# One block with point-to-point waits in place of three blocks, and activation tables loaded ahead

## The chip, the cores and the metric

The kernel runs on the 8 cores of one Trainium2 chip (two dies of four cores). Each core has a matrix engine (PE, with its weight loads PEld), a vector engine (DVE), a scalar engine (ACT), a general engine (POOL) and a sequencer that issues transfers (SP). The cores run the same program on different tokens and exchange nothing. The metric is device microseconds of the slowest core. The median of three runs of the kernel before is 686.98 us.

## What is computed

One macaron layer on 4 sequences of 2048 tokens of 512 numbers, 16 heads of 32:

```
x = x + 0.5 * ffn(layernorm(x))            # int8 weights, each row of x quantised by its own maximum
x = x + attention(layernorm(x))            # rope on q and k, softmax over 2048 keys, Wo, biases
x = x + 0.5 * ffn(layernorm(x))            # the same ffn again
```

## The kernel before, in words

A core owns 1024 tokens (half of a sequence) as queries and needs all 2048 tokens of its sequence as keys and values. Its program is three functions, each with its own block of five instruction streams. At the end of a block every engine waits for every other (lines 1219 and 1227 of the profile are these joins), and a semaphore lives for one block only.

- `feed_forward_and_projections` (p1): for 16 tiles of 128 tokens, the first layer norm, the quantised feed forward, the second layer norm and the projections to q, k and v. Square roots of the variances run on ACT (L68, L549). The q and k rows go through DRAM (`scratch_q`, `scratch_k`) and come back head by head. At its end it has taken the maxima of 22 slots ahead, 16 of head 0 and `AHEAD` = 6 of head 1: a slot is two score matmuls of 512 columns (`max_scores`, L172) and one DVE maximum over 1024 columns (`maximum`, L215). Two pairs of PSUM banks take turns (`scores_bank`). PE's last work is value projections (L649) with these score matmuls between them. ACT's last work is `wo_hi` (L570), POOL's is `wo_lo` (L614), and SP's is four small transfers that put minus the maximum of head 0 into two more rows beside its q rows (L211, semaphore `m_row`).
- `attention` (p2): a head has 16 key tiles, worked off in 8 pairs. For a pair PE makes four matmuls for the exponentials (`exp_scores`, L975, 98 rows: 96 of q and k parts and the two of the maximum), two slots of scores for the next head's maxima (L172), and the products of the pair before with v (L983). ACT takes the exponentials (L917) from three PSUM banks in turn, DVE the maxima (L215), POOL adds up exponentials (L950) so that PE needs few matmuls for the sums (L991). POOL first sets the rows of ones of two k buffers (L179), SP loads the rows of heads 2 and 3. The last head has products with Wo beside it (L1007, L1067), copies of attention rows on ACT (L921, L923), and their low parts on DVE (L876, L885) and POOL (L958).
- `output_and_feed_forward` (p3): for 8 tiles, the rest of the products with Wo (L1181), the residual (L1120), layer norm with a square root on ACT (L68), quantisation (L96), transposes (L103), the second feed forward (L118), and the stores.

The order on each engine is written out by hand; an engine takes its instructions in that order and waits at semaphores. A set of functions for ACT is loaded by an instruction of its own, put ahead of the first activation that needs it: Sqrt at the start (L532), Exp as the first instruction of p2 (L889, a dummy activation), Sqrt again at the first square root of p3 (L68).

Of the kernel before, what the change touches and what calls it, by code (L numbers as in the profile page):

```python
# [8 lines left out]

# [15 lines left out]
P = 128  # L25
E = 512
KC = E // P
H = 16
# [14 lines left out]
def memory(nc, ctx, phase):  # L43
# [95 lines left out]
AHEAD = 6  # L139

# [118 lines left out]
def feed_forward_and_projections(nc, d, keep, ctx):  # L259
    T, S, M = memory(nc, ctx, "p1_")  # L260
# [42 lines left out]
    unit, evac = S("unit_done"), S("unit_evacuated")  # L303
# [4 lines left out]
    a_done, a_used, nm_done = S("max_scores_done"), S("max_scores_used"), S("minus_max_done")  # L308
    m_split, m_turn, m_row = S("minus_max_split"), S("minus_max_turned"), S("minus_max_rows_loaded")
    wo_loaded, bo_loaded, k_ones = S("wo_loaded"), S("o_bias_loaded"), S("k_rows_of_ones_ready")  # L310
    wo_hi_done, wo_split = S("wo_hi_done"), S("wo_split")
# [25 lines left out]
    def scores_bank(n):  # L337
        return p_f[:] if n % 2 == 0 else p_tq[:]
# [4 lines left out]
    block = ctx.enter_context(nc.Block())  # L343

    @block.sync
    def _(sp):
# [67 lines left out]
        sp.wait_ge(bo_loaded, 16)  # L414
        sp.wait_ge(m_row, 16 * N_ROWS)

    @block.vector
    def _(dve):
# [103 lines left out]
        dve.wait_ge(a_used, SLOTS + AHEAD)  # L522

    @block.scalar
    def _(act):
# [46 lines left out]
    @block.gpsimd  # L572
    def _(pool):
# [43 lines left out]
    @block.tensor  # L617
    def _(pe):
# [58 lines left out]

# [23 lines left out]
def attention(nc, d, keep, ctx):  # L702

    T, S, M = memory(nc, ctx, "p2_")
# [30 lines left out]
    ones = T("ones", [P, HD], F32)  # L736
# [9 lines left out]
    x1o_done, exp_table = S("x1_plus_o_bias_done"), S("exp_of_identity_done")  # L746
    ready, k_ones = S("ones_ready"), S("k_rows_of_ones_ready")
    qk_loaded = [S(f"qk_loaded{u}") for u in range(U)]
    a_done, a_used = S("max_scores_done"), S("max_scores_used")
    nm_done, m_split, m_turn = S("minus_max_done"), S("minus_max_split"), S("minus_max_turned")  # L750
    m_row = S("minus_max_rows_loaded")
# [5 lines left out]
    wo_last_loaded = S("wo_of_last_head_loaded")  # L757
    o_hi_done, o_lo_done, last_hi_done = S("o_hi_done"), S("o_lo_done"), S("o_of_last_head_hi_done")
    last_lo_done, wo_term = S("o_of_last_head_lo_done"), S("wo_term_done")
# [29 lines left out]
    block = ctx.enter_context(nc.Block())  # L789

    @block.sync
    def _(sp):
        def load_max_rows(h):
            load_rows_of_minus_max(sp, h - 1, qa[h % U], m_turned, m_turn, m_row)
# [26 lines left out]
        sp.wait_ge(wo_last_loaded, 16 * 2 * 4)  # L821

    @block.vector
    def _(dve):
        dve.memset(ones[:], 1.0).then_inc(ready, 1)  # L825

        def next_maximum(h, r):
            dve.wait_ge(a_done, SLOTS * (h - 1) + r + 1 - AHEAD)
# [25 lines left out]
        for h in range(H):  # L854
            for j in range(PAIRS):
# [7 lines left out]
                if j == MAX_PAIR and h + 1 < H:  # L863
                    dve.wait_ge(a_used, SLOTS * (h + 1) - AHEAD)
                    minus_maximum(dve, h + 1, nm, mx, nm_done)
                if j == TURN_PAIR and h + 1 < H:
                    turn_minus_maximum(dve, h, m_parts, m_turned, m_split, m_turn, m_row)
# [19 lines left out]
    @block.scalar  # L887
    def _(act):
        act.activation(o_out[:, 0:1], keep["id_f"][:, 0:1], ACT.Exp).then_inc(exp_table, 1)  # L889
# [403 lines left out]
```

## Time and profile before

| what | value |
|---|---|
| median of 3 runs | 686.98 us (686.77 to 689.13) |
| the profiled execution | 686.12 us |
| span of its slowest core (core 3), first to last instruction | 683.6 us |
| spans of the eight cores | 678.9 to 683.6 us |
| PE busy | 632.9 us (93%) |
| POOL busy | 529.3 us (77%) |
| DVE busy | 498.0 us (73%) |
| ACT busy | 374.4 us (55%) |

The time is that of the slowest core, so a gain counts only if it reaches every core that is near 683.6. The shares are means over three stages with different limits; what the change touches is the joins near 190 us and 638 us, so the profile is read there, in order of time. The difference between 686.12 and 683.6 is start and end around the span.

### The profile page before, as it was taken

To read this page: it belongs to the slowest core of one execution; us is meant where nothing else is said; L and a number is where in the kernel's file an instruction comes from. 1 tells how busy PE (TensorE), PEld (TensorE's weight loads), DVE (VectorE), ACT (ScalarE), POOL (GpSimd) and SP (SyncE) were. 2 spreads that over 40 slices of the span, in tenths; PEclk is the share of its full clock that TensorE was granted. 3 is DMA by queue.
4 is the path that set the end of the run, shared out by engine and by line. 5 is a ranking of instruction groups with operands and counts; after the bars stand their busy time and mean duration, and the time that the engine had idled before them with its cause. 6 is when DMAs were issued, how large, how long until landed. Compare 5 with 4: busy or idle time off the path is not lost. (4 is left out here: it accounts for less than half of the span.)

```text
span 683.5 us, 15463 instructions; the slowest of 8 cores (678.9 to 683.6 us)
## 1 busy us (share of the span) xinstructions
PE 632.9 (93%) x4680; PEld 404.6 (59%) x4680; DVE 498.0 (73%) x689; ACT 374.4 (55%) x701; POOL 529.3 (77%) x311
## 2 busy tenths in 40 slices
PE   0689999989989999999999999999999999898874
PEld 0367777767856665665666565566656566465631
DVE  3987678638968678778787777777787877375674
ACT  2564343421167667666666676676666767753222
POOL 1967768927579999999999999898898898901245
PEclk9999999999999999999999999999999999998995
DMA  8910324374661220320311303303203000000012
GB/s 244 297 49 0 118 80 159 153 201 148 192 151 47 47 70 10 79 71 10 75 48 37 71 15 73 71 10 80 65 16 71 10 10 2 9 9 9 1 47 78
DMA packets 24335, 50.09 MB, mean 73 GB/s; under 512 B 4960, under 2 KB 7520, under 8 KB 22816
## 3 DMA queue, kind: packets, MB, share of 16 engines
q1 hardware_dynamic: 24256, 49.11, 25.8%
q8 instruction: 41, 0.67, 0.4%
q14 instruction: 38, 0.31, 0.2%
HBM read 31.79 MB, written 14.68 MB: 68 GB/s over the span
## 5 line engine op out<-in xcount | busy, mean ns | idle before, releaser
L917 ACT ACTIVATE p_exponentials<-banks 128x512 f32<-128x512 f32 x512 | 277.3, 595 | 126.6 <-PE banks L975 126.1
L215 DVE TENSOR_REDUCE maxima<-banks 128x1 f32<-128x1024 f32 x234 | 276.1, 1217 | 91.5 <-PE banks L172 91.5
L950 POOL TENSOR_TENSOR p_exp_sums<-p_exp_sums,p_exponentials 128x1024 f32<-128x1024 f32 x120 | 283.4, 2390 | 0.9 <-ACT p_exponentials L917 0.2
L983 PE MATMUL banks<-p_exponentials,v 128*32 128x256 f32 x2048 | 137.7, 387 | 0.0
L983 PEld LDWEIGHTS banks<-p_exponentials,v 128*32 128x32 f32 x2048 | 53.8, 109 | 68.2 <-issue 46.3
L975 PE MATMUL banks<-rows_of_head 98*128 98x512 f32 x256 | 87.7, 424 | 2.4 <-DVE p_ones L825 2.4
L975 PE MATMUL banks<-p_q_rows,p_k_rows 98*128 98x512 f32 x256 | 88.0, 425 | 1.8 <-ACT p_exponentials L917 1.8
L950 POOL TENSOR_TENSOR p_exp_sums<-p_exponentials 128x1024 f32<-128x1024 f32 x30 | 70.8, 2382 | 23.1 <-ACT p_exponentials L917 23.1
L172 PE MATMUL banks<-p_k_rows,p_q_rows 96*128 96x512 f32 x256 | 69.8, 394 | 0.0
L975 PEld LDWEIGHTS banks<-p_q_rows,p_k_rows 98*128 98x128 f32 x256 | 43.8, 191 | 35.8 <-issue 30.6
L975 PEld LDWEIGHTS banks<-rows_of_head 98*128 98x128 f32 x256 | 43.8, 190 | 34.4 <-issue 29.0
L172 PE MATMUL banks<-rows_of_head 96*128 96x512 f32 x212 | 58.8, 399 | 0.0
L172 PEld LDWEIGHTS banks<-p_k_rows,p_q_rows 96*128 96x128 f32 x256 | 48.3, 189 | 11.3
L172 PEld LDWEIGHTS banks<-rows_of_head 96*128 96x128 f32 x212 | 40.5, 191 | 9.7 <-issue 0.3
L436 DVE SCALAR_TENSOR_TENSOR p_rope_products<-p_ps_unit,p_qk_bias,p_cos_sin_cos 128x1024 f32<-128x1024 f32 x24 | 30.6, 1276 | 19.3 <-PE p_ps_unit L649 16.1
L589 POOL TENSOR_TENSOR p_rotated_then_lo<-p_rotated_then_lo,p_rotated_hi 128x1024 f32<-128x1024 f32 x12 | 28.7, 2393 | 11.9 <-ACT p_rotated_hi L529 11.8
L595 POOL TENSOR_TENSOR p_rotated_then_lo<-p_rope_products 128x512 f32<-128x512 f32 x12 | 15.5, 1295 | 18.7 <-DVE p_rope_products L436 18.7
L529 ACT ACTIVATE p_rotated_hi<-p_rotated_then_lo 128x1024 fp32r<-128x1024 f32 x12 | 12.7, 1055 | 31.5 <-POOL p_rotated_then_lo L596 31.5
L991 PE MATMUL banks<-p_exponentials,p_ones 128*32 128x256 f32 x496 | 29.7, 379 | 0.0
L649 PE MATMUL p_ps_unit<-p_x_normed_T_hi,wqk_hi 128*128 128x512 f32 x96 | 28.4, 418 | 0.0
L852 DVE RECIPROCAL p_one_over_sum<-p_sum 128x128 f32<-128x128 f32 x30 | 28.3, 944 | 0.0
L103 PE MATMUL p_ps_xqT<-identity_f,p_x_normed 128*128 128x128 f32 x64 | 12.4, 329 | 17.0 <-ACT p_x_normed L96 17.0
(132 smaller groups left out, 821.7 us busy)
## 6 DMA issues: line engine op xcount, KB each, us to landing
p_k_rows<-scratch_k SPq DMA_DIRECT2D x24, 256.0 KB, 4.5
rows_of_head<-scratch_k SPq DMA_DIRECT2D x21, 256.0 KB, 4.5
scratch_k<-p_rotated_hi SPq DMA_DIRECT2D x8, 512.0 KB, 3.0
scratch_k<-p_rotated_then_lo SPq DMA_DIRECT2D x8, 512.0 KB, 4.0
p_cos_sin_cos<-in_rope SPq DMA_DIRECT2D x4, 768.0 KB, 9.9
rows_of_head<-scratch_q SPq DMA_DIRECT2D x24, 128.0 KB, 4.6
p_q_rows<-scratch_q SPq DMA_DIRECT2D x24, 128.0 KB, 4.7
x<-in_x SPq DMA_DIRECT2D x8, 256.0 KB, 12.2
```

Source lines behind the costliest of these rows:

```text
L172: mm = pe.matmul(out[:, c, :], q_rows[0:ROWS, r // 2 * P:(r // 2 + 1) * P], k_rows[0:ROWS, (2 * (r % 2) + c) * 512:(2 * (r % 2) + c + 1) * ...
L215: dve.tensor_reduce(mx[:, h % 2, r // 2, r % 2:r % 2 + 1], scores, AX.XY, ALU.max).then_inc(used, 1)
L436: dve.scalar_tensor_tensor(prod[:, half], src, bqk[:, j // 2, col:col + 1], rope[:, m % 2, half:half + 2], ALU.add, ALU.mult).then_inc(eva ...
L589: pool.tensor_tensor(rr[:, r % 2], rr[:, r % 2], rh[:, r % 2], ALU.subtract).then_inc(rope_lo, 1)
L595: pool.tensor_tensor(rr[:, r % 2, 0], prod[:, 0, 0], prod[:, 1, 0], ALU.subtract).then_inc(roped, 1)
L649: mm = pe.matmul(p_u[:, k % 2, :], lhs, rhs, start=(i == 0), stop=(i == len(terms) - 1))
L852: dve.reciprocal(rden[:, cols], den[:, cols]).then_inc(inverted, 1)
L917: act.activation(ex[:, kt % RING, c * 512:(c + 1) * 512], p_b[:, half % E_BANKS, :], ACT.Exp, scale=SCALE).then_inc(exp_done, 1)
L950: pool.tensor_tensor(dst, first, ex[:, k % RING, :], ALU.add).then_inc(added, 1)
L975: pe.matmul(p_b[:, half % E_BANKS, :], ka[h % U][0:ROWS + 2, kt * P:(kt + 1) * P], qa[h % U][0:ROWS + 2, c * 512:(c + 1) * 512], start=Tru ...
L983: mm = pe.matmul(p_o[c * HD:(c + 1) * HD, :], v_all[:, kt, h * HD:(h + 1) * HD], ex[:, kt % RING, c * QC:(c + 1) * QC], start=(kt == 0), s ...
L991: mm = pe.matmul(p_d[c * HD:(c + 1) * HD, :], ones[:], src[:, c * QC:(c + 1) * QC], start=start, stop=stop, skip_group_check=True)
```

## The change

All five streams of the three functions are put one behind the other in a single block. Each function now returns its five streams; `program` calls them in turn:

```diff
+def memory(nc, ctx, whole, phase):
-            lambda name: ctx.enter_context(nc.semaphore(phase + name)),
+            lambda name: whole.enter_context(nc.semaphore(phase + name)),
...
-        for phase in (attention, output_and_feed_forward):
-            with ExitStack() as ctx:
-                phase(nc, d, keep, ctx)
+        with ExitStack() as ctx:
+            second = attention(nc, d, keep, ctx, whole)
+        with ExitStack() as ctx:
+            third = output_and_feed_forward(nc, d, keep, ctx, whole)
+        block = whole.enter_context(nc.Block())
+
+        @block.sync
+        def _(sp):
+            first.sync(sp)
+            second.sync(sp)
+            third.sync(sp)
...
```

The semaphores that cross a boundary are shared, so counts of p2 go on from those of p1 (`a_used`, `a_done`, `nm_done`, `m_split`, `m_turn`, `m_row`, `k_ones`). Where p2 touches space or banks of p1 there is a wait:

```diff
     def scores_bank(n):
-        return p_f[:] if n % 2 == 0 else p_tq[:]
+        return p_tq[:] if n % 2 == 0 else p_f[:]
...
+        sp.wait_ge(evac, len(ORDER))
         for h in range(FIRST, U - 1):
             load_rows(sp, d, h, qa[h % U], ka[h % U], qk_loaded[h % U])
 
+        sp.wait_ge(wo_split, 1)
...
+        pool.wait_ge(evac, len(ORDER))
         for u in range(FIRST, U):
             set_k_ones(pool, ka[u], k_ones)
...
             if kt == 0 and c == 0:
-                wait(pe, m_row, 16 * N_ROWS * h)
+                pe.wait_ge(m_row, 16 * N_ROWS * (h + 1))
...
-            wait(pe, a_used, SLOTS * (h - 1) + r - 1 - AHEAD)
+            wait(pe, a_used, SLOTS * h + r - 1)
...
-        pe.wait_ge(ready, 1)
+        pe.wait_ge(evac, len(ORDER) - 1)
...
+                if PAIRS * h + j == 1:
+                    pe.wait_ge(evac, len(ORDER))
+                    pe.wait_ge(keep["ones_ready"], 1)
```

`evac` counts evacuated projection units (40 in all, so `len(ORDER)` is 40). The joins' own waits go: p1's ends on DVE (`a_used`) and SP (`bo_loaded`, `m_row`), p2's on SP. In p3, PE waits for the last rows of Wo and of the last head before its first product, and DVE for `x1o_done`:

```diff
                     dve.wait_ge(wo_done, ga + 1)
+                    dve.wait_ge(keep["x1o_done"], ga + 1)
...
+            if t == 0:
+                pe.wait_ge(keep["wo_last_loaded"], 16 * 2 * 4)
+                pe.wait_ge(keep["last_lo_done"], 2)
```

The tables: the dummy Exp writes a tile of its own and directly follows `wo_hi`, and a dummy Sqrt follows the last exponential. The matrix of ones is set at the start of p1.

```diff
-        act.activation(o_out[:, 0:1], keep["id_f"][:, 0:1], ACT.Exp).then_inc(exp_table, 1)
+        act.activation(keep["table"][:, 0:1], keep["id_f"][:, 0:1], ACT.Exp)
...
+        act.activation(keep["table"][:, 0:1], keep["id_f"][:, 0:1], ACT.Sqrt)
         act.wait_ge(o_stored, 16 * N_STORES * (H - 1))
         for half in range(2):
             act.activation(last_block(o_hi, half), last_block(oT, half), ACT.Copy).then_inc(o_hi_done, 1)
...
+        dve.memset(keep["ones"][:], 1.0).then_inc(keep["ones_ready"], 1)
```

PE where p1 ends and p2 begins, before (the two branches are the end of one block and the start of the next, `release` is the join; `rows_of_head_43` are head 0's rows, `_45` head 1's):

```order
L649 MATMUL p_ps_unit<-p_wv_hi,p_x_normed_T_lo 128x512 x4
L172 MATMUL p_ps_xqT<-rows_of_head_45 128x512 [waits p1_max_scores_used]
L172 MATMUL p_ps_xqT<-rows_of_head_45 128x512
L1219 UNCONDITIONAL_BRANCH
L961 UNCONDITIONAL_BRANCH [waits barrier_Pool_Activation_PE_DVE_SP_release]
L975 MATMUL banks<-rows_of_head_43 128x512 [waits p2_ones_ready]
L975 MATMUL banks<-rows_of_head_43 128x512
L172 MATMUL banks<-rows_of_head_45 128x512 x4
L975 MATMUL banks<-rows_of_head_43 128x512
```

The same place now:

```order
L643 MATMUL p_ps_unit<-p_wv_hi,p_x_normed_T_lo 128x512 x4
L177 MATMUL p_ps_ffn_then_scores<-rows_of_head_45 128x512 [waits a_used]
L177 MATMUL p_ps_ffn_then_scores<-rows_of_head_45 128x512
L964 MATMUL banks<-rows_of_head_43 128x512 [waits evac,k_ones,m_row]
L964 MATMUL banks<-rows_of_head_43 128x512
L177 MATMUL banks<-rows_of_head_45 128x512 [waits a_used]
L177 MATMUL banks<-rows_of_head_45 128x512
L177 MATMUL banks<-rows_of_head_45 128x512 [waits a_used]
L177 MATMUL banks<-rows_of_head_45 128x512
L964 MATMUL banks<-rows_of_head_43 128x512
```

The order of matmuls is as it was; the join is gone, the first exponential's scores wait for three named things, and the first four maximum scores of p2 now each wait for a DVE maximum of p1 (`a_used`) that the join stood for.

ACT around the last exponentials, before:

```order
L917 ACTIVATE p_exponentials<-banks 128x512 [waits p2_exp_scores_done]
L921 ACTIVATE attention_out_T_hi<-attention_out_T 96x512 [waits p2_o_stored]
L921 ACTIVATE attention_out_T_hi<-attention_out_T 96x512
L923 ACTIVATE o_last_hi<-p_o_out 128x256 [waits p2_o_normalised]
L1227 UNCONDITIONAL_BRANCH
L1143 UNCONDITIONAL_BRANCH [waits barrier_Pool_Activation_PE_DVE_SP_release]
L68 ACTIVATE p_statistics<-p_statistics 128x1 [waits p3_norm_statistics] x2
```

And now (`table_warmed` is the dummy Sqrt's output):

```order
L904 ACTIVATE p_exponentials<-banks 128x512 [waits p2_exp_scores_done]
L906 ACTIVATE table_warmed<-identity_f 128x1
L909 ACTIVATE attention_out_T_hi<-attention_out_T 96x512 [waits p2_o_stored]
L909 ACTIVATE attention_out_T_hi<-attention_out_T 96x512
L911 ACTIVATE o_last_hi<-p_o_out 128x256 [waits p2_o_normalised]
L72 ACTIVATE p_statistics<-p_statistics 128x1 [waits p3_norm_statistics] x2
L100 ACTIVATE p_x_normed<-p_x_normed,p_statistics 128x512 [waits p3_norm_scale_step]
```

The dummy Sqrt, and the table load that it calls for, stand ahead of the two copies of the last block of attention rows; in p3 the first square root needs no load any more.

## Rows read from the trace of the kernel before

**Rows 1.** Spans of the cores and mean granted clock: three of the eight.

```profile
core 2: 683.5 us, clock 0.979
core 3: 683.6 us, clock 0.979
...
core 6: 678.9 us, clock 0.984
```

**Rows 2.** Timeline of core 3 at the first join: start us, us, engine line instruction [idle before].

```profile
188.18 0.63 PE L172 MATMUL p_ps_xqT<-rows_of_head 96*128 96x512 f32 x2
...
189.28 1.22 DVE L215 TENSOR_REDUCE maxima<-p_ps_xqT 128x1 f32<-128x1024 f32 x1
...
190.86 1.28 ACT L889 ACT_TABLE_LOAD   x1 [7.32 <-PEq L1219]
...
191.16 1.18 PE L975 MATMUL banks<-rows_of_head 98*128 98x512 f32 x2 [2.36 <-DVE p_ones L825]
...
193.30 2.35 DVE L215 TENSOR_REDUCE maxima<-banks 128x1 f32<-128x1024 f32 x2 [2.29 <-PE banks L172]
...
203.94 0.72 PE L975 MATMUL banks<-rows_of_head 98*128 98x512 f32 x2
```

**Rows 3.** Core 3 by microsecond: from:to length, busy by engine, PE clock, DMA.

```profile
191.00:192.00 1.00, 0.84 (x2) 0.78 (x3) 0.02 (x1) 1.00 (x1) 1.00 (x1) 0.59 0.00 0
...
201.00:202.00 1.00, 1.00 (x5) 0.80 (x4) 0.00 (x0) 0.67 (x2) 0.91 (x1) 0.79 0.97 262
```

**Rows 4.** Timeline of core 6 behind the first join.

```profile
191.57 2.36 DVE L215 TENSOR_REDUCE maxima<-banks 128x1 f32<-128x1024 f32 x2 [1.44 <-PE banks L172]
...
194.68 4.73 POOL L950 TENSOR_TENSOR p_exp_sums<-p_exponentials 128x1024 f32<-128x1024 f32 x2 [1.16 <-ACT p_exponentials L917]
...
199.22 0.73 PE L975 MATMUL banks<-rows_of_head 98*128 98x512 f32 x2
```

**Rows 5.** Stretches behind the join, first row core 2, second core 6.

```profile
194.00:196.00 2.00, 1.94 (x8) 1.16 (x7) 1.29 (x3) 1.84 (x4) 0.17 (x1) 0.85 0.92 205
...
192.00:194.00 2.00, 1.96 (x6) 0.88 (x5) 1.93 (x2) 1.97 (x5) 1.52 (x1) 1.00 1.10 254
```

**Rows 6.** SP's waits, core 3, 180 to 195 us: total us, times, longest.

```profile
SPq L1219 <- PEq L1219: 3.1, 1, 3.1
SPq L415 <- DMA rows_of_head<-minus_max_parts_turned: 0.8, 1, 0.8
```

**Rows 7.** Timeline of core 3, POOL at the first join.

```profile
184.43 4.61 POOL L614 TENSOR_TENSOR wo_lo<-wo_raw,wo_hi 128x2048 fp32r<-128x2048 f32 x1 [1.36 <-DMA scratch_k<-p_rotated_then_lo]
...
190.85 3.54 POOL L179 MEMSET p_k_rows<- 2x2048 f32 x2 [1.82 <-POOLq L1219]
```

**Rows 8.** Timeline of core 3 at the second join.

```profile
637.56 0.39 PE L1067 MATMUL banks<-wo_hi,attention_out_T_lo 96*128 96x512 f32 x1
...
638.27 0.46 PE L1181 MATMUL banks<-wo_last_hi,o_last_hi 32*128 32x512 f32 x1 [0.32 <-PEq L1227]
...
641.16 1.28 ACT L68 ACT_TABLE_LOAD   x1 [5.97 <-DVE p_statistics L1130]
...
642.45 0.21 ACT L68 ACTIVATE p_statistics<-p_statistics 128x1 f32<-128x1 f32 x1
...
646.68 0.63 PE L103 MATMUL banks<-identity_f,p_x_normed 128*128 128x128 f32 x4 [2.38 <-ACT p_x_normed L96]
```

**Rows 9.** Timeline of core 3, end of the last head.

```profile
629.50 1.15 ACT L921 ACTIVATE attention_out_T_hi<-attention_out_T 96x512 fp32r<-96x512 f32 x2
...
630.23 0.69 DVE L876 TENSOR_TENSOR attention_out_T_lo<-attention_out_T,attention_out_T_hi 96x512 fp32r<-96x512 f32 x1 [0.97 <-ACT attention_out_T_hi L921]
...
634.36 0.40 PE L1067 MATMUL banks<-wo_hi,attention_out_T_hi 96*128 96x512 f32 x1
```

**Rows 10.** Core 2 by 4 us, in the last head and behind the second join.

```profile
616.00:620.00 4.00, 1.78 (x6) 1.23 (x5) 3.50 (x4) 1.09 (x2) 0.68 (x1) 0.73 0.13 32
...
644.00:648.00 4.00, 3.06 (x10) 2.60 (x11) 3.88 (x13) 2.24 (x4) 1.45 (x1) 0.65 0.00 0
```

More of the change, by code:

```diff
@@ L10 @@
+from collections import namedtuple
 from contextlib import ExitStack
@@ L139 @@
 AHEAD = 6
+MAXIMA_SIGNALS = ("a_done", "a_used", "nm_done", "m_split", "m_turn", "m_row")
 def rows_in_scratch(scratch):
@@ L302, in feed_forward_and_projections @@
     hi_done, lo_done = S("yT_hi_done"), S("yT_lo_done")
-    unit, evac = S("unit_done"), S("unit_evacuated")
+    unit = S("unit_done")
     roped, rope_hi, rope_lo = S("rope_done"), S("rope_hi_done"), S("rope_lo_done")
@@ L307, in feed_forward_and_projections @@
     rows_loaded, late_rows_loaded = [S(f"qk_loaded{h}") for h in range(2)], S("k_second_half_loaded0")
[L308 to L311, printed above, removed]
+    a_done, a_used, nm_done, m_split, m_turn, m_row = (keep[n] for n in MAXIMA_SIGNALS)
+    bo_loaded, k_ones, wo_split, evac = (keep[n] for n in ("bo_loaded", "k_ones", "wo_split", "evac"))
+    wo_loaded, wo_hi_done = S("wo_loaded"), S("wo_hi_done")
     STEPS = STEPS1
@@ L521, in _, with scalar @@
                 dve.tensor_copy(wf[:], w_int).then_inc(ready, 1)
-        dve.wait_ge(a_used, SLOTS + AHEAD)
-    @block.scalar
-    def _(act):
+    def scalar(act):
         def rope_hi_part(r):
@@ L735, in attention @@
     acc = T("exp_sums", [P, 2, 2, OWN], F32)
-    ones = T("ones", [P, HD], F32)
+    ones = keep["ones"]
     m_parts, m_turned = keep["m_parts"], keep["m_turned"]
@@ L744, in attention @@
     p_o, p_d = banks[:, 7, 0:QC], banks[:, 7, QC:2 * QC]
-    x1o_done, exp_table = S("x1_plus_o_bias_done"), S("exp_of_identity_done")
-    ready, k_ones = S("ones_ready"), S("k_rows_of_ones_ready")
+    x1o_done, wo_last_loaded, last_hi_done, last_lo_done = (
+        keep[n] for n in ("x1o_done", "wo_last_loaded", "last_hi_done", "last_lo_done"))
+    bo_loaded, k_ones, wo_split, evac = (keep[n] for n in ("bo_loaded", "k_ones", "wo_split", "evac"))
     qk_loaded = [S(f"qk_loaded{u}") for u in range(U)]
-    a_done, a_used = S("max_scores_done"), S("max_scores_used")
-    nm_done, m_split, m_turn = S("minus_max_done"), S("minus_max_split"), S("minus_max_turned")
-    m_row = S("minus_max_rows_loaded")
+    a_done, a_used, nm_done, m_split, m_turn, m_row = (keep[n] for n in MAXIMA_SIGNALS)
     b_done, exp_done, pv_done = S("exp_scores_done"), S("exp_done"), S("tile_done")
@@ L820, in _, with vector @@
         sp.wait_ge(o_stored, 16 * N_STORES * (H - 1))
[L821 to L825, printed above, removed]
+    def vector(dve):
         def next_maximum(h, r):
-            dve.wait_ge(a_done, SLOTS * (h - 1) + r + 1 - AHEAD)
+            dve.wait_ge(a_done, SLOTS * h + r + 1)
             maximum(dve, h, r, p_a[:, r % 2], mx, a_used)
@@ L863, in _ @@
                 if j == MAX_PAIR and h + 1 < H:
-                    dve.wait_ge(a_used, SLOTS * (h + 1) - AHEAD)
+                    dve.wait_ge(a_used, SLOTS * (h + 2))
                     minus_maximum(dve, h + 1, nm, mx, nm_done)
                 if j == TURN_PAIR and h + 1 < H:
-                    turn_minus_maximum(dve, h, m_parts, m_turned, m_split, m_turn, m_row)
+                    turn_minus_maximum(dve, h + 1, m_parts, m_turned, m_split, m_turn, m_row)
                 if h == H - 1:
@@ L997, in early_term @@
             if g == 0 and i == 0:
-                pe.wait_ge(a_used, SLOTS * (H - 1) - AHEAD)
+                pe.wait_ge(a_used, SLOTS * H)
+                pe.wait_ge(wo_split, 1)
                 pe.wait_ge(o_hi_done, KC - 1)
@@ L1141, in _, with scalar @@
                     work()
-    @block.scalar
-    def _(act):
+    def scalar(act):
         for t in range(STEPS):
@@ L1196, in program @@
             "m_turned": T("minus_max_parts_turned", [P, SQUARE], F32),
+            "ones": T("ones", [P, HD], F32), "table": T("table_warmed", [P, 8], F32),
         }
+        for name in (*MAXIMA_SIGNALS, "evac", "bo_loaded", "k_ones", "wo_split", "ones_ready", "x1o_done",
+                     "wo_last_loaded", "last_hi_done", "last_lo_done"):
+            keep[name] = whole.enter_context(nc.semaphore(name))
         at = nc.sbuf_base
@@ L1219, in program @@
         with ExitStack() as ctx:
-            feed_forward_and_projections(nc, d, keep, ctx)
+            first = feed_forward_and_projections(nc, d, keep, ctx, whole)
         T("space_of_wo_hi_and_lo", [P, 2, KC, E], F32R)
@@ L1225, in program, with _ @@
         keep["banks"] = whole.enter_context(nc.psum_tensor("banks", [P, N3, E], F32))
-        for phase in (attention, output_and_feed_forward):
-            with ExitStack() as ctx:
-                phase(nc, d, keep, ctx)
+        with ExitStack() as ctx:
[8 more added lines that the diff above has]
+            third.sync(sp)
+        @block.vector
+        def _(dve):
+            first.vector(dve)
+            second.vector(dve)
+            third.vector(dve)
+        @block.scalar
+        def _(act):
+            first.scalar(act)
+            second.scalar(act)
+            third.scalar(act)
+        @block.gpsimd
+        def _(pool):
+            first.gpsimd(pool)
+            second.gpsimd(pool)
+            third.gpsimd(pool)
+        @block.tensor
+        def _(pe):
+            first.tensor(pe)
+            second.tensor(pe)
+            third.tensor(pe)
 def head_columns():
```

76 lines of the change are left out of this document (31 added, 45 removed).

## The prediction

> **What bounds the kernel now.** The cores' spans come first [rows 1]: the time is the slowest core's, core 3 at 683.6, and core 6 runs the same program in 678.9. So the reader has two executions of the same joins to set side by side. The timeline at the first join comes next [rows 2]. PE starts its last matmul of p1 about 188.4 (the second of two from 188.18, which run 0.63) and ends at 188.81; it starts p2 at 191.16, after 2.36 us without work; the releaser named is a memset behind the join, not data. What held the join was DVE: its last maximum of p1 runs 189.28 to 190.50. Then the windows [rows 3]: on core 3 the granted clock is 0.59 in the microsecond in which PE starts again and comes back only in 201 to 202 (0.79); between these it is the lower level, 1.2 GHz (0.59 and 0.79 as means of 1.0 and 0.5 put the fall at 191.2 and the rise at 201.4). On core 6 it stays at 1.00, on core 2 it is back around 195 [rows 5]. Last comes the second join [rows 8], where PE's gap is short but a table load of 1.28 us lies on the way to the first square root.
>
> From its first maximum of p2 on, a core's way through the first three pairs can be measured: core 3 takes 193.30 to 203.94, 10.64 us, to the start of its fourth pair [rows 2], core 6 takes 191.57 to 199.22, 7.65 us [rows 4]. The work is the same, the clock differs, so the clock's fall costs core 3 2.99 us there. Such a delay is not won back later: at the fourth pair core 6 leads by 4.72, and its span is 4.7 shorter [rows 1, 2, 4]. PE is then filled from pair to pair, so a shift at the start of p2 reaches the end.
>
> **First join, the part without the clock.** The three things that PE now waits for are there when it ends p1. The rows of the maximum: SP waited 0.8 for them and then 3.1 at the join [rows 6], which let everyone go about 190.86, so they had landed about 187.7, before 188.81. The rows of ones of heads 0 and 1 are set by POOL before `wo_lo`, which starts at 184.43 [rows 7]. `evac` of 39 is of a unit before the last, evacuated before DVE's last maxima. So PE goes on with the first two exponential scores at about 188.65. Then the new waits on `a_used` act: the first slot of maximum scores needs the maximum before DVE's last, the second slot the last one, at 190.50. PE issues four matmuls at 0.24 from 188.65, to 189.6, so it stands some 0.9 us, and DVE is late next: it goes from one maximum to the next without a break. Its first maximum of p2 moves from 193.30 to 190.50, which is **2.80 us**. Behind the waiting PE stand the scores of the second key tile, and ACT waits for those; core 6's 7.65 already holds DVE's pace in these pairs, so nothing more is charged.
>
> **First join, the clock.** With the join PE has 2.36 us empty before the fall; without it the longest stop is about 0.9, and full work lies before it. No row of before shows that case. The nearest are the two outcomes of the 2.36 gap: 10.64 from DVE's first maximum (core 3) or 7.65 (core 6). As the gap shrinks to less than half, I take core 6's: **2.99 us** more, fourth pair at 190.50 + 7.65 = 198.15 instead of 203.94. Both ends stay in the range; below 7.65 I allow 0.4, an estimate, since core 6's first exponentials still stood behind a load of 1.28 like that of core 3 [rows 2].
>
> **What is moved to hide there.** The Exp load leaves 190.86 and stands behind `wo_hi`, in the 7.32 us in which ACT idled [rows 2]: nothing. `ones` is set at the start of p1, where DVE has nothing to do before its first tile: nothing. POOL ends `wo_lo` at 189.04 [rows 7], waits for the last evacuation (before DVE's maximum of 189.28 [rows 2]), and sets the rows of ones in 3.54: to 192.9. Its first addition comes 3.11 behind DVE's first maximum on core 6 [rows 4], so is due at 193.6: covered by 0.7. Were that cover gone, ACT would wait when it comes round to a tile that POOL has not added. SP's loads of heads 2 and 3 move ahead as well; they are wanted a head later. The wait for `wo_split` stands behind six transfers on SP, and `wo_lo` ends before they are issued.
>
> **Second join.** The last product of p2 starts at 637.56. One product lasts 0.39 [rows 8] and two 0.63 [rows 2], so they follow each other every 0.24, and p3's first could start at 637.80 instead of 638.27: **0.47 us** goes with the join. The new waits of PE there hold nothing: on the last head's low part (see below) and on transfers issued early in p2. The Sqrt load of **1.28 us** leaves the way from statistics to square root to transposes: the square root starts at 642.45, 0.01 behind the load [rows 8]. PE has stood idle for 2.38 when the transposes start at 646.68, and is ready 0.47 earlier; so moving them by 1.75 leaves an idle time of 1.10 and PE is not what is late next. The load now stands with its dummy (about 0.21, as the square root of a column [rows 8]) ahead of the copies of 629.50: these move by up to 1.49. The low part on DVE then ends near 632.4 instead of 630.92; PE's first need of it is 634.36 [rows 9]. Hidden with 1.9 to spare; DVE's reciprocal behind it slips by 0.1 at most, and what hangs on it is wanted only at 637.8.
>
> The Trainium skill speaks against that number (ScalarE: Activation LUTs, What ACT_TABLE_LOAD costs): a switch costs the load of 1283 ns and a drain of about 1380 ns, 2.66 us in all. By it 1.38 more would come off at the second join, 678.0 in all, and at the new place the copies would move by 2.9, DVE's low part to 633.8, still ahead of PE. The trace shows no drain at the old place, where ACT had idled for 5.97 [rows 8]; no row shows a load right behind running activations.
>
> **The sum.** 2.80 + 2.99 + 0.47 + 1.28 = 7.54 us. The profiled execution took 686.12, of which 683.6 is the span; 678.6 would be its counterpart. It was 0.86 faster than the median of the runs, 686.98, which I predict from: **679.4**. A measurement of this kernel can tell about 0.5% (3.4 us) from no change.
>
> **Rivals.**
>
> *The clock falls anyway.* PE still stops for 0.9 and then shortly at other maxima, and it is the slowest of eight cores that counts: one that falls is enough. Cores 2, 3 and 6 do the same and differ in the clock [rows 3, 5], which speaks for chance. Against it: the falls came behind 2.36 without work. The 2.99 is lost: 682.4.
>
> *Another core sets the end.* Core 2 had its clock back by 196 [rows 5], so it should have led core 3 by some 3 us; it ends at 683.5 [rows 1], because its clock fell again in the last head, 0.73 in 616 to 620 with PE busy for 1.78 of 4 [rows 10]. The change leaves that stop alone (products with Wo wait for low parts). Such a core gains 2.80 + 0.47 + 1.28 = 4.55, with a part of the 2.99: 682.4 at worst, 681 for a part.
>
> *More goes with the load than its row shows.* If the switch of tables held ACT for 1.38 more, the time would be 678.0 (the rule above). The square root starts 0.01 behind the load, and the load's releaser is the statistics [rows 8]: there is hardly a place for it.
>
> *Slower.* PE enters head 0 with waits in every pair, is never quite full, and the clock stays low on some core far beyond the 10.2 us from 191.2 to 201.4 of core 3 [rows 3]. At 1.2 GHz core 3 lost 2.99 in 10.2 us, 0.29 per us. With that stretch the time is 682.4. To be slower by 3.4 than 686.98, 8.0 more must go, 27 us more at the low level: the place is heads 0 and 1 and the point is a stretch of 38 us. One of 45 us would give 682.4 + 34.8 x 0.29 = 692.5. Nothing like it is in p2 of before: core 6 holds 1.00 through the same waits [rows 5].
>
> **How the numbers follow.** Forecast 0.59; more with the load 0.01; clock falls anyway 0.17; another core sets the end 0.11; tables stay 0.04; slower 0.03; 0.05 for a gain that another stop takes back to within 0.5%. Executions differ by 0.86 (profiled against median). The range: below, 679.4 less 0.4 for the exponentials, less 1.4 where the stop of 2.38 behind the second join costs a core its clock and 1.10 no longer would (0.65 in 644 to 648 on core 2 [rows 10] is 2.8 us at half speed), less 0.86: 676.7. Above, 682.4 and 0.86: 683.3. Faster by over 0.5% means under 683.5: the first five cases, 0.92, less 0.05 for those in which the second and third meet: 0.87. Within 0.5%: 0.05 and 0.04 of those, 0.09. Slower: 0.03 and the last 0.01, 0.04.
>
> **What would show it.** Right: PE's stop between p1 and p2 under 1.2 us and ended by DVE maxima; DVE's maxima without a break there; clock 1.00 from 188 to 206 on the slow cores; the fourth pair 7.2 to 7.7 behind DVE's first maximum of p2; the Exp load near 183.6 of today's time and the Sqrt load right behind the last exponential, none at p3's first square root; p3's first product 0.24 behind p2's last. Wrong: a window at 0.50 behind the join; PE waiting for `m_row`; ACT waiting for POOL's additions in head 1; PE waiting at L1067's place for a low part; a last head longer than before on the slowest core.

## The result and the profile after

The changed kernel ran in 680.02, 680.25, 681.69 and 697.53 us, the last a disturbed execution; such executions are left out of the times and ratios below. Against the kernel before the ratio is 0.9894, with a 95% interval of 0.987 to 0.9918. On 686.98 that is 679.7 (678.0 to 681.3); 679.4 was forecast. Run again beside experiments, it gave 680.9 us and 0.9903 (0.9885 to 0.9921).

The profiled execution took 681.69. Spans and mean granted clock of its cores:

```profile
core 3: 678.3 us, clock 0.976
...
core 5: 680.2 us, clock 0.978
...
core 7: 676.2 us, clock 0.976
```

The slowest core is now core 5, and core 3, the slowest before [rows 1], has won 5.3. Core 3 at the first join, timeline:

```profile
184.63 1.28 ACT L876 ACT_TABLE_LOAD   x1
...
188.91 0.63 PE L177 MATMUL p_ps_ffn_then_scores<-rows_of_head 96*128 96x512 f32 x2
189.37 0.63 PE L964 MATMUL banks<-rows_of_head 98*128 98x512 f32 x2
...
190.01 1.22 DVE L220 TENSOR_REDUCE maxima<-p_ps_ffn_then_scores 128x1 f32<-128x1024 f32 x1
...
191.14 2.35 DVE L220 TENSOR_REDUCE maxima<-banks 128x1 f32<-128x1024 f32 x2
191.37 0.71 PE L177 MATMUL banks<-rows_of_head 96*128 96x512 f32 x2 [0.90 <-DVE maxima L220]
...
198.98 0.73 PE L964 MATMUL banks<-rows_of_head 98*128 98x512 f32 x2
```

The reader compares with [rows 2]. PE goes from p1's last scores (188.91) straight into p2's first (189.37); its longest stop is 0.90, ended by DVE's maximum. DVE's last maximum of p1 ends at 191.23 and the first of p2 begins at 191.14 (rows overlap a little), where 2.80 lay between them. The Exp load stands alone in ACT's idle time, right behind `wo_hi`. And the clock, by windows:

```profile
191.00:192.00 1.00, 0.63 (x3) 0.57 (x4) 1.00 (x2) 0.00 (x0) 1.00 (x2) 1.00 0.67 131
192.00:196.00 4.00, 3.63 (x28) 2.07 (x26) 3.30 (x4) 2.93 (x6) 3.14 (x3) 1.00 0.97 225
201.00:202.00 1.00, 1.00 (x17) 0.42 (x16) 1.00 (x2) 1.00 (x2) 1.00 (x2) 1.00 0.87 188
```

It stays at 1.00 (2.4 GHz), where [rows 3] had 0.59 and 0.79 at the two ends of a stretch at 1.2. The same holds on all eight cores. The second join of core 3, PE, DVE and ACT:

```profile
623.36 1.28 ACT L906 ACT_TABLE_LOAD   x1
624.65 0.20 ACT L906 ACTIVATE table_warmed<-identity_f 128x1 f32<-128x1 f32 x1
...
631.28 0.39 PE L1060 MATMUL banks<-wo_hi,attention_out_T_lo 96*128 96x512 f32 x1
631.60 0.49 PE L1172 MATMUL banks<-wo_last_hi,o_last_hi 32*128 32x512 f32 x1
...
633.09 0.69 DVE L1111 TENSOR_TENSOR p_x_tile<-banks,x 128x512 f32<-128x512 f32 x1 [3.65 <-PE banks L1172]
...
634.96 0.20 ACT L72 ACTIVATE p_statistics<-p_statistics 128x1 f32<-128x1 f32 x1 [6.05 <-DVE p_statistics L1121]
...
639.26 1.09 PE L107 MATMUL banks<-identity_f,p_x_normed 128*128 128x128 f32 x4 [1.62 <-ACT p_x_normed L100]
```

Here [rows 8] had a load at the square root; now it is at 623.36, behind the last exponential, and the square root has none. But p3's first product stands 0.32 behind p2's last, and DVE's first addition starts 1.49 behind that product.

A core's span is split at five events: the end of DVE's last maximum of p1, the start of the fourth pair, p2's last product, the first transposes, the end. From the timelines and spans:

| stretch | core 3 before | core 3 after | core 5 after | all cores before | all cores after |
|---|---|---|---|---|---|
| to DVE's last maximum of p1 | 190.50 | 191.23 | 192.56 | 189.62 to 190.50 | 190.16 to 192.56 |
| to the fourth pair | 13.44 | 7.75 | 7.76 | 9.60 to 13.44 | 7.75 to 7.80 |
| to p2's last product | 433.62 | 432.30 | 433.87 | 432.28 to 435.10 | 432.28 to 433.88 |
| to the first transposes | 9.12 | 7.98 | 7.97 | 9.11 to 9.13 | 7.96 to 7.98 |
| to the end | 36.92 | 39.04 | 38.04 | 36.92 to 38.56 | 37.11 to 39.27 |

The second row is the gain. It was largest, 5.5 to 5.7, on cores 0, 3, 4 and 7, four of the five that were near the end before. The fourth row is the other one. The rest varies from core to core, mostly with the clock, as on core 5:

```profile
140.00:144.00 4.00, 2.30 (x8) 2.05 (x9) 0.77 (x2) 2.15 (x4) 2.37 (x1) 0.68 0.87 203
616.00:620.00 4.00, 1.84 (x7) 1.52 (x8) 3.15 (x3) 0.88 (x2) 0.33 (x1) 0.92 0.15 36
...
644.00:648.00 4.00, 4.00 (x13) 2.65 (x12) 2.88 (x9) 0.78 (x2) 0.00 (x0) 0.67 0.00 0
```

It fell in p1, in the last head and behind the second join. Behind the second join it fell on all eight cores, before on five; in p1 on six, before on none in the execution shown.

### The profile page after: what moved, and what is told of

Its sections match the earlier page's. It is cut to its first block, busy times and chain, and to the rows that moved or that the text cites. A ratio compares the mean times of both kernels' runs of the same rounds, so it can differ in the third digit from the quotient of the medians.

```text
span 680.2 us, 15460 instructions; the slowest of 8 cores (676.2 to 680.2 us)
## 1 busy us (share of the span) xinstructions
PE 633.7 (93%) x4680; PEld 404.3 (59%) x4680; DVE 498.6 (73%) x689; ACT 374.7 (55%) x702; POOL 528.9 (78%) x311
## 4 chain that ended last, share of the span: by engine, by line
PE 85%; issue 5%; DVE 4%; ACT 2%; DMA 2%; POOL 1%; SPq 1%; DVEq 0%; POOLq 0%; ACTq 0%
PE banks L964 21%; PE banks L972 19%; PE banks L177 16%; PE p_ps_unit L643 14%; PE banks L980 6%; DMA x<-in_x 2%; PE banks L997 2%; PE banks L1172 1%; PE p_ps_ffn_then_scores L122 1%; PE p_ps_yT_then_scores L669 1%; PE banks L122 1%; DVE p_x_normed L84 1%; PE p_ps_xqT L177 1%; ACT p_exponentials L904 1%; PE p_ps_xqT L107 1%
## 5 line engine op out<-in xcount | busy, mean ns | idle before, releaser
L177 PEld LDWEIGHTS banks<-rows_of_head 96*128 96x128 f32 x212 | 39.9, 189 | 10.5 <-issue 1.3
L584 POOL TENSOR_TENSOR p_rotated_then_lo<-p_rotated_then_lo,p_rotated_hi 128x1024 f32<-128x1024 f32 x12 | 28.7, 2394 | 11.9 <-ACT p_rotated_hi L525 11.8
L980 PE MATMUL banks<-p_exponentials,ones 128*32 128x256 f32 x496 | 29.7, 379 | 0.0
```

The lines of the kernel that those rows point to most:

```text
L177: mm = pe.matmul(out[:, c, :], q_rows[0:ROWS, r // 2 * P:(r // 2 + 1) * P], k_rows[0:ROWS, (2 * (r % 2) + c) * 512:(2 * (r % 2) + c + 1) * ...
L584: pool.tensor_tensor(rr[:, r % 2], rr[:, r % 2], rh[:, r % 2], ALU.subtract).then_inc(rope_lo, 1)
L980: mm = pe.matmul(p_d[c * HD:(c + 1) * HD, :], ones[:], src[:, c * QC:(c + 1) * QC], start=start, stop=stop, skip_group_check=True)
```

## Experiments

Ratios are to the kernel before, run on the same chip. "First stretch" is from DVE's last maximum of p1 to the fourth pair (row two above), "fell there" counts cores whose clock went to 1.2 GHz behind the first join.

| kernel | us | ratio | first stretch | fell there |
|---|---|---|---|---|
| join1_kept | 685.8 | 0.9967 (0.9954 to 0.998) | 10.43 to 13.45 | 8 |
| pe_stop | 686.5 | 0.9983 (0.9963 to 1.0003) | 9.26 to 13.12 | 5 |
| before_warm | 684.9 | 0.996 (0.9946 to 0.9974) | 9.58 to 9.62 | 0 |
| join2_kept | 683.3 | 0.9937 (0.9916 to 0.9959) | 7.75 to 7.79 | 0 |
| after_again | 680.9 | 0.9903 (0.9885 to 0.9921) | 7.75 to 7.79 | 0 |
| no_sqrt_dummy | 682.5 | 0.9924 (0.9908 to 0.9941) | 7.75 to 7.79 | 0 |
| low_early | 675.9 | 0.9833 (0.9813 to 0.9852) | 7.76 to 7.79 | 0 |
| fill_p3 | 680.4 | 0.9895 (0.9871 to 0.9919) | 7.75 to 7.80 | 0 |
| low_early_fill | 677.2 | 0.9848 (0.9826 to 0.987) | 7.75 to 9.35 | 2 |
| before_low_early | 685.6 | 0.9966 (0.9949 to 0.9983) | 9.59 to 13.23 | 4 |
| dve_pad | 680.9 | 0.9901 (0.9873 to 0.9929) | 7.76 to 7.80 | 0 |

### What makes the clock fall at the first join

**join1_kept** puts the first function's streams in a block of their own:

```diff
+        streams([first])
+        streams([second, third])
```

> The change with two blocks: the first join stays, the second goes, the tables as in the change. Theory (what the first join gives is DVE's first maximum 2.8 us earlier and a clock that doesn't fall): PE stands 2.2 to 2.4 us at the join again, DVE's first maximum of p2 starts 2.8 us behind the end of its last one of p1, the granted clock falls to the lower level behind the join on several cores, and on those the fourth pair comes 10.4 to 10.6 us behind the first maximum instead of 7.9. Time 683 to 686, 2.8 to 5.8 above the change's 680.25. Rival (the fall behind the join is not the join's, or it only moves to another place of the same core): only the 2.8 is lost on the slowest core, 683.0, and no core shows more than 8 us from first maximum to fourth pair.

The theory held in the main: the clock fell on all eight cores, on five of them with a first stretch of 11.9 to 13.5, on three for a shorter time (10.4 to 10.5). The first maximum came 2.0 to 2.85 behind the last of p1, not 2.8 on each. The ratio of 0.9967 is clear of the change's 0.9903.

**pe_stop** keeps the single block and holds PE alone:

```diff
         pe.wait_ge(evac, len(ORDER) - 1)
+        pe.wait_ge(a_used, SLOTS + AHEAD)
```

> The change with one wait more: PE's first scores of p2 wait for DVE's last maximum of p1, so that PE stands some 2.2 us there without any join. Theory (a stop of PE of this length brings the fall, whatever holds PE): the clock falls behind it on several cores, 10.4 to 10.6 us from first maximum to fourth pair there; DVE's first maximum comes 1.3 us behind its last one of p1 (two exponential scores of 0.24 and a slot of 0.63 with its way) instead of at once. Time 681.5 where no slow core falls, 684.5 where one does. Rival (the fall hangs on the join, its branches and the start of another block): no fall on any core, 7.9 on all, 681.5.

Core 3, timeline and windows:

```profile
189.90 1.19 PE L964 MATMUL banks<-rows_of_head 98*128 98x512 f32 x2 [2.04 <-DVE maxima L220]
...
192.05 2.35 DVE L220 TENSOR_REDUCE maxima<-banks 128x1 f32<-128x1024 f32 x2 [2.51 <-PE banks L177]
...
202.59 0.72 PE L964 MATMUL banks<-rows_of_head 98*128 98x512 f32 x2
```

```profile
192.00:196.00 4.00, 4.00 (x10) 2.66 (x10) 2.57 (x3) 2.17 (x4) 0.40 (x2) 0.50 0.97 217
196.00:200.00 4.00, 4.00 (x22) 1.89 (x21) 2.14 (x2) 1.09 (x2) 3.46 (x2) 0.51 0.74 177
```

No join stands there, and yet the clock is at 0.50 for 8 us and the fourth pair comes 10.54 behind the first maximum. Four cores fell so, one for a shorter time, three not: the rival that the fall hangs on the join is out. Without a fall the first stretch is 9.26 to 9.31, so the stop by itself costs 1.5 against the change. The time is 2 above the 684.5 expected; in the profiled execution core 7, the slowest, had a fall in the last head too (433.89 to p2's last product).

**before_warm** turns it round, three blocks and no long stop:

```diff
+        q_rows, k_rows = first_rows[1]
+        for n in range(7):
+            pe.matmul(p_y[:, n % 2, :], q_rows[0:ROWS, 0:P], k_rows[0:ROWS, 0:512], start=True, stop=True)
```

> The kernel before, three blocks kept, with seven more matmuls at the end of PE's work in p1 (96 rows, 512 columns, into a bank that nothing reads any more), 1.7 us of work in the stop ahead of the join. Theory: PE's stop at the join falls from 2.36 to some 0.7, the clock stays at 1.00 behind the join on all cores, the fourth pair comes 7.7 to 7.9 behind DVE's first maximum on all cores (10.4 to 10.6 on four before), and nothing else moves: the cores that fell there gain 2.7 to 3.0; the time goes to 684 to 686, as far as the slowest core is one of them. Rival (the fall comes from what PE does behind the join, where pairs are thin with waits): cores fall as before, 10.4 to 10.6, 686 to 687.

Core 3:

```profile
189.77 1.75 PE L679 MATMUL p_ps_yT_then_scores<-rows_of_head 96*128 96x512 f32 x7
...
192.28 0.70 PE L978 MATMUL banks<-rows_of_head 98*128 98x512 f32 x2 [0.76 <-DVE p_ones L828]
...
193.55 2.36 DVE L215 TENSOR_REDUCE maxima<-banks 128x1 f32<-128x1024 f32 x2 [1.41 <-PE banks L172]
...
201.20 0.73 PE L978 MATMUL banks<-rows_of_head 98*128 98x512 f32 x2
```

The join is there, the stop is 0.76, no core fell, and the fourth pair is 7.65 behind the first maximum. PE's work behind the join is what it was before, so the rival that this work brings the fall is out. Seven useless matmuls gave 0.4% (0.26 to 0.54%). It also corrects the split of the forecast: the first maximum starts 1.93 behind the end of the last of p1 (at 191.62), not 2.80 as in [rows 2]. So 0.87 of those 2.80 was PE's first scores at the low clock. Core 6 of the kernel before, which did not fall, shows the same: its first maximum starts at 191.57, 1.96 behind the end of its last at 189.61. A fall of 10 us costs 13.44 - 9.60 = 3.84, the join without a fall 9.60 - 7.75 = 1.85. Cores 1, 2 and 5 of the kernel before, where the clock was low for 3 to 4 us only, took 10.46 to 10.57 there: 0.9 for the fall.

### The table load and the second join

**no_sqrt_dummy** takes the dummy out:

```diff
-        act.activation(keep["table"][:, 0:1], keep["id_f"][:, 0:1], ACT.Sqrt)
```

> The change without its dummy Sqrt, one block kept. Theory: the load of 1.28 us comes back ahead of p3's first square root; from p2's last product to the first transposes 9.25 us instead of 7.97, PE idle 2.8 there instead of 1.56; 681.5 against the change's 680.25. Rival (a part of the 1.28 is hidden, as PE has other products there and the fall of the clock behind the stop comes anyway): under 0.5 us, 680.7.

```profile
635.19 1.28 ACT L72 ACT_TABLE_LOAD   x1 [6.03 <-DVE p_statistics L1120]
636.48 0.20 ACT L72 ACTIVATE p_statistics<-p_statistics 128x1 f32<-128x1 f32 x1
```

From p2's last product to the transposes it took 9.25 on all eight cores instead of 7.97: the load is worth its own 1.28, to 0.01.

**join2_kept** keeps dummy and second join:

```diff
+        streams([first, second])
+        streams([third])
```

> The change with two blocks: the first join goes, the second stays, and the dummy Sqrt stays at the end of the last exponentials, in the block before. Theory: p3's first product starts 0.7 us behind p2's last instead of 0.3, and the table load of 1.28 stays behind the last exponential, none at the first square root: 680.6 to 680.8, +0.4 to +0.5 on the change's 680.25. Rival (tables are loaded block by block, as the Trainium skill, ScalarE activation tables: per-element evaluation and per-set limits, Table sets in the compiler and the runtime, has it): the load comes back to the first square root of p3, 1.28 more lies on the chain, 682.0.

ACT of core 3:

```profile
622.65 1.28 ACT L906 ACT_TABLE_LOAD   x1
...
634.59 1.28 ACT L72 ACT_TABLE_LOAD   x1 [6.38 <-DVE p_statistics L1121]
635.89 0.20 ACT L72 ACTIVATE p_statistics<-p_statistics 128x1 f32<-128x1 f32 x1
```

The rival is right: Sqrt is loaded twice, once for the dummy and again as the next block begins to need it. The Trainium skill (ScalarE activation tables: per-element evaluation and per-set limits, Table sets in the compiler and the runtime) states that the back end places the loads per block. The trace agrees with it. The stretch to the transposes is 9.51 to 9.60, as p3's first product also comes 0.97 to 1.06 behind p2's last, over the 0.7 expected; why was not tried. Here the dummy hid the load only as long as no block ended between it and the use.

**dve_pad** asks why DVE's first addition of p3 comes 1.49 behind the product:

```diff
+        for n in range(8):
+            dve.wait_ge(keep["ones_ready"], 1)
         dve.wait_ge(o_hi_done, len(O_PIECES) + 1)
```

> The change with eight waits more in DVE's stream, ahead of its low part of the last block, all long fulfilled. In the change DVE's first addition of p3 starts 1.49 us behind p3's first product, in the kernel that kept the first join 1.13, with the same order of work. Theory (where DVE's instructions are fetched differs with the length of the stream ahead): the 1.49 goes to about 1.1 and from p2's last product to the first transposes goes from 7.97 to 7.61. Rival (it is PE's signal that is late when its stream does not stop): 1.49 and 7.97 as they are.

Core 3, PE and DVE:

```profile
632.48 0.39 PE L1062 MATMUL banks<-wo_hi,attention_out_T_lo 96*128 96x512 f32 x1
632.80 0.49 PE L1174 MATMUL banks<-wo_last_hi,o_last_hi 32*128 32x512 f32 x1
...
640.10 0.63 PE L107 MATMUL banks<-identity_f,p_x_normed 128*128 128x128 f32 x4 [1.24 <-ACT p_x_normed L100]
```

```profile
633.93 0.69 DVE L1113 TENSOR_TENSOR p_x_tile<-banks,x 128x512 f32<-128x512 f32 x1 [3.30 <-PE banks L1174]
```

The addition starts 1.13 behind the product, and to the transposes it is 7.62 (7.61 or 7.62 on all eight cores). More instructions made DVE earlier. So the position of DVE's instructions in its stream cost the change 0.36, and PE's signal is not late. The traces bear on the theory too. In every profile with 1.49 to 1.51 here, a transfer of instructions (queue 14, 8 KB) starts 0.63 to 0.92 behind the start of this addition, on all eight cores. In dve_pad it starts 5.3 to 5.6 ahead of it, in join1_kept 2.4 to 2.7, in join2_kept 0.04 to 0.44 and in the three kernels with all three blocks 2.7 to 3.1, and there the addition comes 1.03 to 1.14 behind the product. So the fetching of instructions is the likely cause; whose instructions the transfer carries is not shown. The 0.36 is too little to show in the time.

### The stops that the change left alone

**after_again** is the change once more.

> The change itself once more, beside the next three on one chip. Theory: from DVE's last maximum of p1 to the fourth pair 7.75 to 7.8 us on all eight cores, the clock at 1.00 there on all; from p2's last product to the first transposes 7.97; whether the clock falls in p1, in the last head and behind the second join differs from core to core and from the first profile. Ratio to the kernel before 0.987 to 0.992. Rival (the gain at the first join was that execution's luck): some core falls there again, 10 us and more.

Nothing fell at the first join; in the last head the clock fell on five cores (three in the first profile), behind the second join on eight.

**low_early** moves three low parts on DVE ahead of PE's need:

```diff
-    LOW_PARTS_AT = {3: (0,), 4: (1,), 5: (2,), 6: (3,), 7: (4, 5)}
+    LOW_PARTS_AT = {1: (0,), 2: (1,), 3: (2,), 6: (3,), 7: (4, 5)}
```

> The change with three low parts of DVE in the last head two pairs earlier, ahead of PE's need. Theory: PE's stop of 2.22 us in the last head goes, and with it the falls of the clock there; from the fourth pair of head 0 to p2's last product 430.1 us on all cores instead of 432.3 (no fall) or 433.9 (fall); 680.25 - 2.2 - 1.0 = 677. Rival (DVE's additions are what is late: the stop only moves to the next wait): 432.3 still, 680.25.

PE of core 5 in the change, then of core 3 here:

```profile
615.20 0.73 PE L964 MATMUL banks<-p_q_rows,p_k_rows 98*128 98x512 f32 x2
618.16 1.90 PE L997 MATMUL banks<-wo_hi,attention_out_T_lo 128*128 128x512 f32 x6 [2.22 <-DVE attention_out_T_lo L833]
```

```profile
612.75 0.73 PE L964 MATMUL banks<-p_q_rows,p_k_rows 98*128 98x512 f32 x2
613.32 1.54 PE L997 MATMUL banks<-wo_hi,attention_out_T_lo 128*128 128x512 f32 x6
```

The stop is gone and with it every fall there: from fourth pair to p2's last product 429.81 to 429.86 on all cores. Against the change that is 2.4 on a core that did not fall there and 4.0 on one that did. At 675.9 us this beats both kernels; the change itself took 680.9 beside it.

**before_low_early** makes that edit alone in the kernel before.

> The kernel before, three blocks, with the low parts two pairs earlier and nothing else. Theory (the stop in the last head is a cost of its own, that the change leaves alone): from the fourth pair of head 0 to p2's last product 429.8 on all cores, the falls at the first join stay on some cores; 2.5 to 4 us under the kernel before: 684. Rival (the gains are the same one, since a clock that falls is what both remove): under 1.5 us, 686.

The same stretch is 429.82 to 429.87 there, four cores still fell at the first join, and the time gains 0.34% (0.17 to 0.51%), some 2.3 us and a little under the 2.5 to 4 expected. The time alone would leave the rival open (under 1.5); the stretch and the falls do not. So the two gains are not one and the same: stops are separate, and each core's luck at each adds up.

**fill_p3** fills PE's stop ahead of the transposes:

```diff
+            if t == XQT - 1:
+                for lhs, rhs in wo_terms(keep, 0, ["blocks"])[0:6]:
+                    pe.matmul(banks[:, N3 - 1, :], lhs, rhs, start=True, stop=True)
```

> The change with six more matmuls of 128 rows and 512 columns (into a bank whose first real product comes later and overwrites it) in PE's stop of 1.56 us ahead of p3's first transposes. Theory (the stop brings the fall behind the second join): the clock stays at 1.00 from 636 to 652 on all cores; from the first transposes to the end of the span 36.9 us instead of 37.1 to 39.3; 679.2 against 680.25. Rival (the fall comes from the thin work behind the transposes): falls on all cores as in the change, 38.2 in the mean, 680.25 or up to 0.2 more.

The windows of core 5, here and in the second run of the change:

```profile
640.00:644.00 4.00, 3.99 (x20) 3.04 (x19) 3.87 (x14) 2.25 (x4) 1.45 (x1) 1.00 0.00 0
```

```profile
640.00:644.00 4.00, 4.00 (x12) 3.10 (x12) 3.87 (x12) 1.52 (x3) 0.94 (x1) 0.58 0.00 0
```

The theory was right on the clock: 1.00 on all cores from 636 to 652, where eight of eight had fallen. What the fall costs shows at the transposes of the second tile. PE of core 5, in the second run of the change and then here:

```profile
639.47 0.63 PE L107 MATMUL banks<-identity_f,p_x_normed 128*128 128x128 f32 x4 [1.57 <-ACT p_x_normed L100]
...
646.15 0.60 PE L107 MATMUL banks<-identity_f,p_x_normed 128*128 128x128 f32 x4
```

```profile
641.01 0.63 PE L107 MATMUL banks<-identity_f,p_x_normed 128*128 128x128 f32 x4
...
646.13 0.60 PE L107 MATMUL banks<-identity_f,p_x_normed 128*128 128x128 f32 x4
```

They come 6.68 behind the first tile's with the fall and 5.12 without it. Over the 104 cores of the thirteen profiles this distance is 5.07 to 5.13 where the clock did not fall (40 cores), 6.37 to 6.71 where it was low for 3 to 4 us (54), and 7.46 to 7.91 where it was low for about 7 us (10). So the shorter fall costs 1.3 to 1.6 at that place, and PE does set the pace there. The rival is out: with the stop filled, no core fell behind the transposes of the first tile until after 652.

To the end of the span little of it is left: from the first transposes 36.4 to 37.7, mean 37.19, against 37.53. Of the 1.55 won in the mean, 0.41 was lost at the fifth tile and 0.79 behind it. At the fifth tile one DVE instruction takes 0.54 or three times as long. Core 4 and core 5 here:

```profile
652.09 0.54 DVE L84 TENSOR_SCALAR p_x_normed<-p_x_tile,p_statistics 128x512 f32<-128x512 f32 x1
```

```profile
653.61 1.65 DVE L84 TENSOR_SCALAR p_x_normed<-p_x_tile,p_statistics 128x512 f32<-128x512 f32 x1
```

It was slow on six cores here (1.62 to 1.65) and on three in the second run of the change. An addition on POOL (L1158) begins about 0.1 behind it in both cases; what decides was not tried. From the fourth tile on the clock was also low for longer here (14.5 us in the mean, against 10.7), and whether the fill brings that on is open too.

**low_early_fill** has both edits.

> The change with both edits: the low parts two pairs earlier and the six extra matmuls ahead of p3's first transposes. Theory (a fall behind the second join costs the span some 0.5 to 1 us, and only where it comes): no fall from 600 to 650 on any core, from the first transposes to the end 36.4 in the mean instead of 36.7, slowest core up to 1 less than with the low parts alone, 675.2 against 675.9. Rival (p3 is bound by DVE behind the transposes, so PE's clock buys nothing there): 675.9, same.

No core fell from 600 to 650, and the time is not better than with the low parts alone (the intervals overlap). The theory's price of 0.5 to 1 fell short of the 1.3 to 1.6 above, but there was little to save: low_early had a fall behind the second join on two cores only, and the slow DVE instruction came on six cores here against three there. From the first transposes to the end the mean is 36.82, against 36.69. On two cores, moreover, the clock fell at the first join, core 0 by windows:

```profile
192.00:196.00 4.00, 3.63 (x17) 2.07 (x19) 3.30 (x3) 2.73 (x6) 3.15 (x2) 0.69 1.01 219
```

PE's stops there are those of the change (0.90 and 0.37). So a short stop lets the clock fall too, rarely: on 2 of the 64 cores of the eight profiles with that stop, both in this one execution, against 24 of 32 behind a stop of 2.0 to 2.4. The Trainium skill bears on this (TensorE: Matmul & The Clock Gate, What's actually happening): the hardware looks at activity in a window that runs free of the kernel. That after equal stops the clock falls on one core and not on the next agrees with it.

## Why the prediction was right, and where its steps missed

- **First join.** The forecast was 5.79 on core 3 (2.80 and 2.99); its first stretch went from 13.44 to 7.75, 5.69. The mechanism is shown: a stop of PE brings the fall with or without a join (pe_stop), and without the stop the join brings none (before_warm). The split was wrong: 1.85 for the join and 3.84 for the clock, as 0.87 of the "part without the clock" was clock. The fourth pair is 7.84 behind the first maximum on core 3, over the 7.2 to 7.7 forecast.
- **Second join, 0.47.** This step failed. PE's first product did come 0.39 earlier behind p2's last (0.32 for 0.71), but the chain runs over DVE, and DVE's first addition came no earlier. Core 3 before, DVE:

```profile
639.31 0.69 DVE L1120 TENSOR_TENSOR p_x_tile<-banks,x 128x512 f32<-128x512 f32 x1 [3.59 <-PE banks L1181]
```

  From p2's last product [rows 8] to this addition lie 1.75, after the change 1.81. The prediction took PE's start for the chain's. no_sqrt_dummy shows the term by itself: with the join gone and the load at its old place, the way from p2's last product to the transposes is 9.25, against 9.12 before. So the term was 0.13 lost in place of 0.47 won. dve_pad gives 0.36 back, which makes it 0.22 won.
- **Sqrt load, 1.28.** Right in size: 1.28 between no_sqrt_dummy and the change. PE's idle time is 1.62, not 1.10, for want of the 0.47. The argument against the rival "tables stay" ("now the dummy is that first function") was incomplete: in join2_kept the dummy stands in the same place and the load comes back.
- **No drain.** The rule of 2.66 per switch (the Trainium skill, ScalarE: Activation LUTs, What ACT_TABLE_LOAD costs) doesn't hold here: right behind the last exponential, which ends at 623.34, the load runs 1.28 and the dummy follows at 1.29, and taking the dummy out costs 1.28.
- **The other rivals.** "The clock falls anyway" is real but rare (2 of 64), and "slower" found no support: no core of the change was below 1.00 from 188 to 206. POOL's cover held: its memsets ended at 193.75, its first addition began at 194.62 (190.21 and 3.54; 0.7 of cover was forecast). So did that of the copies behind the Sqrt load: on core 3 DVE's low part ends at 626.17, and PE needs it at 628.08, the 1.9 to spare that were forecast.
- **Low end.** The allowance for a shorter stop that no longer costs the clock behind the second join went the other way: eight cores fell, five before. The price of 1.4 was right (1.3 to 1.6, under fill_p3), so cores 3, 4 and 7, which had not fallen there before, lost it now.
- **Another core sets the end.** A part of this came in the profiled execution: core 5 ends last with falls in p1 and in the last head, its stretch to p2's last product 433.87 for 432.28 on the best core. That is 0.25 longer than core 3's of before, one of the signs named for being wrong; but it is the old stop (2.22 for 2.23) with a fall of the clock behind it, and the dummy held nothing up. The stop that the prediction named as left alone was worth another 5.0 us (low_early, 680.9 to 675.9).

So the sum of 7.54 stands near the measured 7.3 (686.98 to 679.7; 5.6 to 8.9 by the interval), but not term by term, and what a core's clock does elsewhere moves it as much as the small terms. On core 3, 5.69 and 1.14 (9.12 to 7.98) were won and 1.32 in the last head, and 0.73 in p1 and 2.12 in p3 were lost: 5.3. Of the 2.12, 1.56 is the fall behind the second join and 1.17 the slow DVE instruction at the fifth tile, with 0.6 won behind it. The first join's gain has the size that the prediction gave it; that the total came so near is in part luck.

## What to carry to other kernels

Look for PE's stops of some 2 us in a row of full work: each costs about its own length and, on cores that differ from run to run, a stretch at half clock. In the four profiles with such a stop at the first join it hit four to eight of the eight cores, and the slowest core sets the time. Read what the stretch costs right behind it (3.84 at the first join, 1.3 to 1.6 behind the second), and then whether it reaches the end: fill_p3 won the 1.5 and lost most of it again further on. It is enough to shorten or fill the stop; merging blocks is one way, seven spare matmuls or an earlier DVE step are others. A table load moved ahead belongs in the same block as its use (join2_kept loaded it twice), and a gain of PE at a seam counts only if the chain behind it starts on PE.

## What was not expected of the hardware

Eight fulfilled waits in DVE's stream made DVE 0.36 us earlier at a place some 7 us behind them, on all eight cores. The fall behind the second join is not explained by the stop ahead of it alone: with about 1.6 us of it eight cores fell in the change, two in low_early; with 2.4 us five fell before. Falls in p1 (between 23 and 43, and between 140 and 146) came on some cores of old and new kernels alike (two in before_low_early, six in the change); what decides which was not tried. The slow DVE instruction of the fifth tile (1.6 instead of 0.54) came on none of the 24 cores in the profiles of the kernel before, before_warm and before_low_early, and on 46 of the 80 in those of the change and its variants, so the change brought that cost with it; the rest of p3 varies as well, and neither was followed up.
